# Ends of two layers by token halves, a feed-forward taken half by half, loads moved to SyncE, gates spread by DMA, and value biases folded into the output projections

### What is the reference?

```python
def _L0_xattn_ref(Q, K, V):          # 16 heads of 8, causal within 64 positions
    q, k, v = (z.reshape(B, S, H, d_k).transpose(0, 2, 1, 3) for z in (Q, K, V))
    scores = jnp.where(causal_mask, jnp.einsum('bhqd,bhkd->bhqk', q, k) * scale, finfo.min)
    return jnp.einsum('bhqk,bhkd->bhqd', jax.nn.softmax(scores, -1), v) ...

def _L0_ffn_ref(x, ...):             # 8 experts, each takes its own 128 tokens
    x_attn = xn @ attn_w.T + attn_b + flat
    h = gelu(einsum('mend,edh->menh', xe, w1) + b1); eo = einsum('menh,ehd->mend', h, w2) + b2
    return gelu(eo @ next_w.T + next_b)

def _L1_xattn_ref(query, key, value, Wq, bq, Wk, bk, Wv, bv, Wo, bo):
    q, k, v = query @ Wq.T + bq, key @ Wk.T + bk, value @ Wv.T + bv    # 16 heads of 8
    q = q * cq + _rotate_half(q) * sq_;  k = k * ck + _rotate_half(k) * sk_
    return (softmax(q k^T / sqrt(8)) v) @ Wo.T + bo

def _L1_ffn_ref(x, w_gate, w1_e, w3_e, w2_e, w1_s, w3_s, w2_s):
    # combine: sigmoid scores, 2 of 4 groups, 4 of 16 experts, normalised (tokens x 16)
    g = silu(einsum('th,efh->tef', x, w1_e)); u = einsum('th,efh->tef', x, w3_e)
    return einsum('tef,ehf,te->th', g * u, w2_e, combine) + swiglu(x, w1_s, w3_s, w2_s)

def _L2_xattn_ref(query, key, value):                                  # one head of 128
    return softmax(q k^T / sqrt(128)) @ value

def _L2_ffn_ref(src, ...):           # attention whose values and outputs are mixtures
    v = einsum('bsd,bhse,hedp->bhsp', x, gv, Wv)                       # 2 of 8 experts
    src = _ln(src + einsum('bhsp,bhse,hepd->bsd', o, go, Wo), ln1_g, ln1_b)
    return _ln(src + relu(src @ W1 + b1) @ W2 + b2, ln2_g, ln2_b)

def _L3_xattn_ref(x, y, mask, W_kv, b_kv, W_q, b_q, W_o, b_o):         # 16 heads of 8
    kv = x @ W_kv + b_kv; q = y @ W_q + b_q
    return (softmax(where(mask == 0, -1e20, q k^T / sqrt(8))) v) @ W_o + b_o

def _L3_ffn_ref(x, Wg, bg, w1, b1, w2, b2, w3, b3):
    # each of 16 experts picks 32 tokens by softmax over the tokens; three matrices, relu between
    out = (relu(relu(tok @ w1 + b1) @ w2 + b2) @ w3 + b3) * vals[..., None]
    return zeros.at[bidx, idx].add(out)

for i in range(4):                   # 16 x 64 = 1024 tokens of 128
    x = x + _Li_xattn_ref(_layernorm(x), ctx, ctx)        # layer 3: (ctx, _layernorm(x), mask)
    x = x + _Li_ffn_ref(_layernorm(x))
```

### Which lines change?

- X is loaded in two token halves, and most of the loads that ScalarE issued are issued by SyncE after X and the small tables have landed. The first rotation of keys is taken out of PSUM by ScalarE and done by GpSimd; ScalarE also writes the first values.
- The value biases of the second and fourth layers' attentions are sent through the output projection once (`bo1`, `bo3`), and the values are then plain copies, half of them made in the middle of the attention.
- In the second layer's feed-forward the gates are turned in full precision, stored in DRAM, and spread over the partitions by DMA, in place of the matmuls of `expand`. The lag of the gated sums grows from 4 to 6 chunks.
- The last four or so summands of the second and third layers' sums, and the last two of the fourth's, are added for one token half and then for the other; so is the store of the result.
- The third layer's dense feed-forward (`W1`, `W2`) runs for half 0, then for half 1.
- `keep_busy` issues matmuls whose result nobody reads, in front of several waits of TensorE.

```diff
+GATES_TURNED = 3
 TIE = 1e-37
+FILL = {(3, 0): 7, (4, 0): 4, (5, 0): 12}
 L3_LAG = 5
 HI_ON_ACT = (1, 2, 3)
 OUT_SLOT = 0
...
-            for bb in range(2):
-                sp.dma_start(X[64 * bb:64 * bb + 64, :, :], io["x"][8 * bb:8 * bb + 8].rearrange("t s d -> s t d"))\
-                    .then_inc(ld_x, 16)
+            for p in range(2):
+                for bb in range(2):
+                    at = 8 * bb + 4 * p
+                    sp.dma_start(X[64 * bb:64 * bb + 64, 4 * p:4 * p + 4, :],
+                                 io["x"][at:at + 4].rearrange("t s d -> s t d")).then_inc(ld_x[p], 16)
...
+            for p in range(2):
+                sp.wait_ge(ld_x[p], 32)
+            sp.wait_ge(ld_small, 48)
+            sp.dma_start(ctxV, io["ctxV"]).then_inc(ld_ctxV, 16)
+            sp.dma_start(stage[:, 0:L0W], io["w_l0"]).then_inc(ld_l0, 16)
+            sp.dma_start(rows[:, :], io["rows"].partition_broadcast(P)).then_inc(ld_rows, 16)
             sp.dma_start(wb[:, :], io["wb"]).then_inc(ld_wb, 16)
-            sp.dma_start(sel[:, :, :], io["sel"]).then_inc(ld_sel, 16)
+            sp.dma_start(sel[:, :, :], io["sel"][:, 0:4, :]).then_inc(ld_sel, 16)
             sp.dma_start(differ[:, :, :].bitcast(F32), differ_in[:, :].rearrange("p (q n) -> p q n", q=4))\
                 .then_inc(ld_rank, 16)
             sp.dma_start(beaten[:, :, :].bitcast(mybir.dt.uint16), beaten_in[:, :].rearrange("p (q n) -> p q n", q=4)).then_inc(ld_rank, 16)
             sp.dma_start(bounds[:, :], bounds_in[:, :]).then_inc(ld_rank, 16)
+            for bb in range(2):
+                sp.dma_start(maskI[64 * bb:64 * bb + 64, :, :],
+                             io["mask"][8 * bb:8 * bb + 8].rearrange("t q k -> q t k")).then_inc(ld_mask, 16)
+            for bb in range(2):
+                sp.dma_start(ctxR[64 * bb:64 * bb + 64, :, :],
+                             io["ctx"][8 * bb:8 * bb + 8].rearrange("t s d -> s t d")).then_inc(ld_ctxR, 16)
 
...
+            wait_read(sp, "gt1", 2)
+            sp.dma_start(kept_gates1[:, :], GT1).then_inc(l1_kept, 16)
+            sp.wait_ge(l1_kept, 16)
+            for c in range(8):
+                i = c % len(SPREAD1)
+                if c >= len(SPREAD1):
+                    sp.wait_ge(l1_gated, c - len(SPREAD1) + 1)
+                for j in range(2):
+                    sp.dma_start(SPREAD1[i][64 * j:64 * j + 64, :],
+                                 kept_gates1[2 * c + j, :].partition_broadcast(64)).then_inc(ld_spread1[i], 16)
...
-            sp.wait_ge(x_final, 1)
-            for bb in range(2):
-                sp.dma_start(io["y"][8 * bb:8 * bb + 8].rearrange("t s d -> s t d"), X[64 * bb:64 * bb + 64, :, :])\
-                    .then_inc(stored, 16)
-            sp.wait_ge(stored, 32)
+            for p in range(2):
+                sp.wait_ge(x_final, p + 1)
+                for bb in range(2):
+                    at = 8 * bb + 4 * p
+                    sp.dma_start(io["y"][at:at + 4].rearrange("t s d -> s t d"),
+                                 X[64 * bb:64 * bb + 64, 4 * p:4 * p + 4, :]).then_inc(stored, 16)
+            sp.wait_ge(stored, 64)
...
-            rsqrt(0)
             pool.wait_ge(ld_small, 48)
             settle(pool.tensor_tensor(headcol[:, :], const("headof")[:, 0:HP], const("headof")[:, HP:H], ALU.add))
             pool.wait_ge(ld_ctxT, 16)
             keys(0, 0)
+            rsqrt(0)
+            pool.wait_ge(xn_ready[1], 1)
             keys(0, 1)
             attention_keys(0)
+            by_key = lambda x: x.rearrange("p (b k) -> p b k", k=S)
+            wait_read(pool, "k1a", 2)
+            settle(pool.tensor_tensor(by_key(KT[:, :]), by_key(KT[:, :]), over(const("cos1"), 16), ALU.mult))
+            wait_read(pool, "k1b", 2)
+            settle(pool.tensor_tensor(by_key(KT2), by_key(KT2), over(const("sin1"), 16), ALU.mult))
+            settle(pool.tensor_tensor(KT[:, :], KT[:, :], KT2, ALU.add))
...
+            for t in range(2, T):
+                keys(1, t)
+                if t in (3, 4, 5, 6):
+                    m, c = (t - 3) // 2, ((slice(0, 5), slice(5, 9))[(t - 3) % 2])
+                    pool.wait_ge(ff_hi, FF_PARTS["w1"] + m + 1)
+                    pool.tensor_tensor(w_l1_lo[:, m, c, :], w_l1[:, m, c, :], w_l1_hi[m][:, c, :].bitcast(F32),
+                                       ALU.subtract).then_inc(w1_lo, 1)
...
-            rsqrt(7)
-
-            for p in range(2):
-                pool.wait_ge(xn_ready[p], 8)
-            settle(pool.tensor_tensor(XN[0][:, :, :], XN[1][:, :, :], over(row("ln1_gr"), T), ALU.mult))
-            settle(pool.tensor_tensor(XN[0][:, :, :], XN[0][:, :, :], over(row("ln1_br"), T), ALU.add))
-            pool.tensor_tensor(XN[0][:, :, :], XN[0][:, :, :], over(row("b2_2"), T), ALU.add).then_inc(y1_ready, 1)
+            settle(pool.tensor_tensor(row("ln1_br"), row("ln1_br"), row("b2_2"), ALU.add))
+
+            def by_row(dst, src, name, op):
+
+                return pool.tensor_tensor(dst, src, over(row(name), 4), op)
+
+            y1 = [XN[0][:, 4 * p:4 * p + 4, :] for p in range(2)]
+            rsqrt(7, [0])
+            pool.wait_ge(xn_ready[0], 8)
+            settle(by_row(y1[0], XN[1][:, 0:4, :], "ln1_gr", ALU.mult))
+            rsqrt(7, [1])
+            by_row(y1[0], y1[0], "ln1_br", ALU.add).then_inc(y1_ready, 1)
+            pool.wait_ge(xn_ready[1], 8)
+            settle(by_row(y1[1], XN[1][:, 4:8, :], "ln1_gr", ALU.mult))
+            by_row(y1[1], y1[1], "ln1_br", ALU.add).then_inc(y1_ready, 1)
...
             act.dma_start(ctxT[:, :], io["ctxT"]).then_inc(ld_ctxT, 16)
-            act.dma_start(ctxV, io["ctxV"]).then_inc(ld_ctxV, 16)
-            act.dma_start(rows[:, :], io["rows"].partition_broadcast(P)).then_inc(ld_rows, 16)
-            for bb in range(2):
-                act.dma_start(maskI[64 * bb:64 * bb + 64, :, :],
-                              io["mask"][8 * bb:8 * bb + 8].rearrange("t q k -> q t k")).then_inc(ld_mask, 16)
-            act.dma_start(stage[:, 0:L0W], io["w_l0"]).then_inc(ld_l0, 16)
-            for bb in range(2):
-                act.dma_start(ctxR[64 * bb:64 * bb + 64, :, :],
-                              io["ctx"][8 * bb:8 * bb + 8].rearrange("t s d -> s t d")).then_inc(ld_ctxR, 16)
+            act.wait_ge(ld_small, 48)
...
+            def plain_values(i, n, m):
+
+                name = f"v{i}.{n}"
+                wait_full(act, name, m + 1)
+                for j in range(2):
+                    r = slice(64 * j, 64 * j + 64)
+                    act.activation(VX[i % 3][r, 8 * n + 4 * m:8 * n + 4 * m + 4, :, j, 0:8],
+                                   half(slot(name), m)[r].rearrange("p (b h j d) -> p b h j d", b=4, h=HP, j=2)[:, :, :, j, :],
+                                   ACT.Copy).then_inc(read(name), 1)
...
+            def second_keys(name, out, bias):
+
+                for p in range(2):
+                    wait_full(act, name, p + 1)
+                    act.activation(half(out, p), half(slot(name), p), ACT.Identity, bias=bias).then_inc(read(name), 1)
+
+            def first_values():
+
+                act.wait_ge(ld_ctxV, 16)
+                act.wait_ge(cleared, 8)
+                for j in range(2):
+                    r = slice(64 * j, 64 * j + 64)
+                    ins = act.activation(VX[0][r, :, :, j, 0:8], ctxV[r], ACT.Copy)
+                ins.then_inc(vx_ready, 1)
...
+            for turned, name, o, bv in (("bv", "bo", "bo1", BV[0]), ("bv3", "bo3", "bo3", BV[1])):
+                wait_full(act, turned, 1)
+                act.activation(bv, slot(turned)[:, 0:128], ACT.Copy).then_inc(read(turned), 1)
+                wait_full(act, name, 1)
+                act.activation(row(o), slot(name)[:, 0:128], ACT.Copy).then_inc(read(name), 1)
...
-            dve.wait_ge(ld_x, 32)
-            norm(0, X)
-            dve.wait_ge(ld_small, 48)
             for p in range(2):
-                rope1_cos("k1a", col("bk1"), KT, p)
+                dve.wait_ge(ld_x[p], 32)
+                stats_of(0, X, p)
             for p in range(2):
-                wait_read(dve, "k1a", p + 1)
-                rope1_sin("k1b", col("bk1p"), KT, big[:, 2, :], p, k_ready)
-            dve.wait_ge(ld_ctxV, 16)
-            dve.wait_ge(cleared, 8)
-            for j in range(2):
-                r = slice(64 * j, 64 * j + 64)
-                ins = dve.tensor_copy(VX[0][r, :, :, j, 0:8], ctxV[r])
-            ins.then_inc(vx_ready, 1)
+                scale(0, X, p)
+            scaled(0)
...
-                if c >= 6:
-                    dve.wait_ge(acc_full, ACC_COUNT["l1"] + c - 5)
-                dve.tensor_tensor(HID1[c % 6], SG[c % 2], slot(f"U.{c}"), ALU.mult).then_inc(read(f"U.{c}"), 1)
+                if c >= 8:
+                    dve.wait_ge(acc_full, ACC_COUNT["l1"] + c - 7)
+                dve.tensor_tensor(HID1[c % 8], SG[c % 2], slot(f"U.{c}"), ALU.mult).then_inc(read(f"U.{c}"), 1)
 
             def gated(c):
 
```

(184 more changed lines are left out.)

114 lines of the change are left out of this document (62 added, 52 removed).

### What does the profiler show before the change?

The page is one execution under the profiler, slowest core; times in us unless marked ns, Lnnn a source line. Parts: engine busy times, 40 slices in busy tenths (PEclk is TensorE's granted clock), DMA queues, the critical chain, the costliest instruction groups (busy, mean ns, idle before and its releaser), DMA issues. The chain is left out here.

```text
span 677.7 us, 13338 instructions
## 1 busy us (share of the span) xinstructions
PE 573.1 (85%) x5481; PEld 453.7 (67%) x5481; DVE 485.7 (72%) x820; ACT 234.3 (35%) x425; POOL 318.5 (47%) x286
## 2 busy tenths in 40 slices
PE   3586969679965888899999999999997688779996
PEld 1244834457854466788888888888884524557886
DVE  2997288767466659879797888888664667576764
ACT  0264526633513334022130404040303139375540
POOL 5522244010022258979797979797806258100000
PEclk9887998969985899999999999999998979899999
DMA  9910060000000015989594959586804000008311
GB/s 276 323 23 1 1 245 1 3 0 1 1 0 1 15 17 163 230 176 253 118 261 108 270 114 248 133 219 152 211 13 187 0 1 2 2 3 310 126 63 31
DMA packets 25995, 72.92 MB, mean 108 GB/s; under 512 B 5632, under 2 KB 11504, under 8 KB 25328
## 3 DMA queue, kind: packets, MB, share of 16 engines
q1 hardware_dynamic: 23248, 65.24, 36.2%
q10 hardware_dynamic: 2688, 6.84, 3.3%
HBM read 66.76 MB, written 1.11 MB: 100 GB/s over the span
## 5 line engine op out<-in xcount | busy, mean ns | idle before, releaser
L1744 PEld LDWEIGHTS psum<-stage,big 128*128 128x128 f32 x1280 | 151.7, 192 | 6.8 <-issue 1.6
L1744 PE MATMUL psum<-stage,big 128*128 128x128 f32 x1280 | 154.9, 276 | 1.5 <-DVE big L1411 1.5
L629 POOL TENSOR_TENSOR rstd<-vareps,minus_half 128x4 f32<-128x4 f32 x22 | 23.2, 1054 | 174.8 <-DVE vareps L1027 174.8
L702 POOL TENSOR_TENSOR big<-big 128x512 f32<-128x512 f32 x43 | 55.2, 1283 | 6.5 <-DVE big L1398 6.4
L1398 DVE TENSOR_TENSOR big<-psum,big 128x1024 f32<-128x1024 f32 x43 | 52.4, 1220 | 6.0 <-PE psum L1603 5.4
L1601 PE MATMUL psum<-KX_r,ctxR_sb_r 128*128 128x512 f32 x128 | 54.4, 425 | 0.0
L1603 PE MATMUL psum<-KX_r,PT_r 128*128 128x512 f32 x128 | 50.5, 395 | 0.0
L1602 PE MATMUL psum<-stage_r,PT_r 128*128 128x512 f32 x128 | 50.1, 391 | 0.0
L881 ACT ACTIVATE KX_r<-stage 128x1280 fp32r<-128x1280 f32 x8 | 10.2, 1273 | 100.3 <-DMA stage<-in_w_l 100.3
L1601 PE MATMUL psum<-PT_r,stage_r 128*128 128x512 f32 x100 | 44.0, 440 | 1.0 <-DVE KX L1275 0.5
L933 ACT ACTIVATE PB<-PB,rsum 128x64 f32<-128x64 f32 x128 | 31.5, 335 | 37.4 <-DVE rsum L1390 37.4
(11 more groups left out here) (279 smaller groups left out, 1344.6 us busy)
## 6 DMA issues: line engine op xcount, KB each, us to landing
stage<-in_w_l SPq DMA_DIRECT2D x16, 512.0 KB, 6.2
gate_ring<-kept_outputs SPq DMA_DIRECT2D x32, 256.0 KB, 8.1
VX<-kept_outputs SPq DMA_DIRECT2D x32, 256.0 KB, 4.5
stage<-in_w_l ACTq DMA_DIRECT2D x1, 4224.0 KB, 31.7
OC<-kept_outputs SPq DMA_DIRECT2D x16, 256.0 KB, 9.5
XT<-kept_outputs SPq DMA_DIRECT2D x16, 256.0 KB, 8.6
small<-kept_outputs SPq DMA_DIRECT2D x16, 256.0 KB, 7.9
PB<-kept_outputs SPq DMA_DIRECT2D x16, 256.0 KB, 6.3
```

The lines of the kernel that those rows point to most:

```text
L702: settle(pool.tensor_tensor(yb[:, :, 0:4, :], yb[:, :, 0:4, :], yb[:, :, 4:8, :], ALU.add))
L1744: ins = pe.matmul(ACC[:, 128 * t:128 * t + 128], x[:, 128 * t:128 * t + 128], w, start=first and t % 4 == 0, stop=True, skip_group_check=True)
```

### How fast was the old version?

| | |
|---|---|
| time, median of three (lowest to highest) | 685.27 us (684.52 to 685.34) |
| profiled execution: time; span | 679.6 us; 677.7 us |
| TensorE busy | 573.1 us (85%) |
| VectorE busy | 485.7 us (72%) |
| GpSimd busy | 318.5 us (47%) |
| ScalarE busy | 234.3 us (35%) |
| mean granted clock of TensorE | 0.943 |

### Did it help?

The kernel now needs 3.2% less time.

| | before | after |
|---|---|---|
| median of the timed runs, us | 685.31 (684.52 to 686.05, 4 runs) | 661.75 (656.4 to 662.95, 4 runs) |
| ratio, 95% interval | | 0.9677 [0.9628, 0.9726] |
| profiled execution, us (span) | 679.6 (677.7) | 662.5 (660.7) |
| granted TensorE clock, mean of the span | 0.943 | 0.954 |

The change makes the kernel 3.2% faster.

The account below looks back on a forecast made before the run. TensorE, busiest at 573 of 678 us, was taken to mostly wait for a chain through VectorE or run at half clock where changed. Terms were stated to sum to -23 us from 685.3, giving 662; 650 to 674, 8 times in 10.

Parts of the forecast that it names:

- filler matmuls: Second layer's first feed-forward products and 205 to 216 us: fillers keep TensorE active through waits; half of 8 taken, -4 us.
- The third layer's feed-forward by halves: Third layer's feed-forward: no value additions holding the slot, half 1's matmuls under half 0's normalisation, -6 us.
- The four value-bias jobs on TensorE: Four bias jobs added to the kernel: +1 us.
- Opening: Kernel start: X in halves ahead of the large loads, key rotation moved to ScalarE and GpSimd, -5 us.
- Gate matmuls to DMA: Second layer: 16 gate-expanding matmuls, 4.8 us where TensorE has no gap, become DMA spreads, -5 us.
- VectorE's load: Value biases leave VectorE and half the w_l1 split goes to GpSimd: -3 us.
- ends by halves: Ends by halves let a norm start about 1.3 us earlier in each of two layers: -2.5 us.
- Attention ends: Eight filler matmuls stand in front of each attention's last value product, on a tight path: +3 us.
- value products before the last attention: The third layer's value products, taken out of its feed-forward, return before the last attention: +2 us.
- End: Kernel end: the last sum and the store by halves, -1.5 us.
- The rival: Late gates through DRAM, GpSimd behind, fillers delaying attention ends cost 25 us, giving 687 us; slower given chance 0.05.

### Why was the prediction right: the time held, its reasons only in part?

The kernel took 661.75 us for a forecast of 662, inside 650 to 674, ratio 0.9677 [0.9628, 0.9726]. The main causes are the third layer's feed-forward taken half by half (7.0 us of its stage), two GpSimd instructions moved out of the way at the start of the third layer (6.5 us) and the opening (8.8 us), less 7.0 us that four small jobs on TensorE and a lower clock behind them took back. The first was in the forecast for a half-wrong reason, the second was not in it at all, the opening was priced at 5, and the loss at 1 us. The closeness is luck: misses cancelled. The sum was also added up wrong: the forecast's own terms give -21 us, so 664.3, not the -23 and 662 that it states. The medians lie 23.6 us apart and the two traces 17.0, so 2 us more or less decide nothing.

The kernels with one change ran at other times than the kernel after, when the kernel before took 680.2 and 680.3 us and not 685.3. So small differences between totals below settle nothing, and the reasons rest on the lengths of stages.

**GpSimd's weight split, 6.5 us and not in the forecast.** The forecast put -4 us on filler matmuls that would hold the clock through TensorE's waits, half of what full clock would give back at two places, one of them the start of the third layer. That step failed. With all fillers taken out the kernel took 661.16 us, and the start of the third layer, after a dip to 0.60 over 4 us, ran at clock 0.97: 19.40 us for the stage. What changed there is a line that the forecast passed over: the change lets GpSimd split the third layer's weights (w_qkv, two instructions of 2.88 us) later, the first behind the simple attention's scores and the second behind the gates. In the kernel before they ran beside and ahead of two normalisations. With only the two splits put back, fillers in place, the kernel took 668.47 us, ratio 0.9795 [0.9734, 0.9856], and the stage 25.59 us (before 25.63, after 19.13). Beside the first split VectorE's four scalings take 3.73 us instead of 1.11 (3.68 before). The second stands in GpSimd's own order ahead of the inverse root: with the splits back that root starts at 210.86 us, behind the split's end at 210.75, and in the kernel before 2.9 us behind its input. TensorE idles for both, and its next products run at half clock. The Trainium skill, page "GPSIMD Engine Reference", section "8. Key points", says that GpSimd shares its SBUF interfaces with VectorE, with contention for VectorE instructions in a two-port mode or with two SBUF inputs. The traces show such a hold-up for the scalings (1.11 to 3.73 us); in which mode these ran, they do not show. The half clock was real, and the forecast looked for its cure in TensorE's stream when the late input was the larger part: with the splits back, 2.6 of the 6.5 us are the stretched scalings, 2.6 the delayed root, and 1.3 remain for the clock (0.58 from 199 to 203 us, against 1.00 in after). That division is reckoned, not run. In the kernel before the clock's part is larger: it was at 0.50 from 198 to 216 us, and the columns at 197.79, ahead of the first split, ran at half clock already.

**The third layer's feed-forward by halves, -6 forecast, -7.0 measured.** The size was right and the main reason not borne out. About 4 of the 6 (hidden products at 519.09 us, not near 515) were put down to the 3.60 us of value additions which held a slot ahead of the second half's columns. With those additions still gone and only the order by whole layers put back, the kernel took 667.33 us and the stage 35.01 us, the same as before's 35.03 (after: 28.07). TensorE waits 4.34 us for the second half's normalised rows before it may start on the first half's hidden products, which stand ready, and the 16 products behind the wait take 9.62 us, where two groups of 8 take 3.70 and 3.60. Of the clock, the Trainium skill, page "TensorE: Matmul & The Clock Gate", section "What's actually happening", says that "the default state is throttled, and activity releases the throttle". The trace agrees: the stretch behind the wait was granted 0.74, and 1.00 where the halves alternate. So removing the value additions gave nothing without the order by halves. What their removal is worth alone stays open, for in that kernel the second half's rows also came 1.7 us later in the stage than in the kernel before (9.2 and 7.5 us), behind a sum by halves and a scaling of 2.05 us, not 1.12, beside a GpSimd instruction.

**The four value-bias jobs on TensorE, +1 forecast, cost 6.7 to 7.0 us.** They were priced as small matmuls. They stand in line ahead of the second attention's columns, as a chain of transposition, ScalarE copy, matmul and copy: the columns come 3.7 us later, and the products behind, 3.75 and 3.10 us instead of 1.96 and 1.97, are at half clock. With the same jobs moved behind matmuls of the first layer the second attention's scores start 6.65 us earlier, and the kernel took 655.33 us (655.15 to 655.61; the kernel after 656.4 to 662.95, but the intervals of the two ratios overlap). That the idle time in the chain brought the half clock is likely and not certain: with the loads put back as before, TensorE was as idle in the same chain (busy 1.72 of 4.00 us, against 1.78), its clock stayed at 1.00, and the chain cost 2.8 us. In the kernel after the chain gives back nearly all that the opening won.

**Opening, -5 forecast.** The first scores start 8.8 us earlier, 4.8 of them by loads in halves and in order: with the loads as before the scores start at 20.22 us, not 15.39. But that kernel took 661.99 us in all, no measurable loss: it caught up 4.2 us ahead of the second attention, where its products ran at full clock. The other 3.9 are put down to the key rotation off VectorE, less 0.6 for X landing earlier, by elimination: no run put the rotation back. By the second attention's scores the kernel after was 1.5 us ahead of the kernel before.

**Gate matmuls to DMA, -5 forecast.** The second feed-forward gained 5.0 us, but only 2.2 by this. With the 16 gate matmuls put back, and the shorter lag that goes with them, the stage took 52.46 us against 50.22, and the whole kernel 661.45. The term was sized by busy time, 16 times a duration of 382 ns; but a pair of these takes 0.45 us from its start to the next product's, 0.22 us apiece, about 3.5 us. The third layer's mixtures gained another 3.4 us that no term named; other kernels with the same mixtures gained 0.8 to 3.9, so its size is loose and its cause open. The other 2.8 us of the feed-forward belong with the terms for VectorE's load and for the ends by halves (-3, and about -1.3 of the -2.5, forecast for this layer), and no run separates them.

**Attention ends, +3, and value products before the last attention, +2.** The second and last attention lengthened by 2.0 and 4.2 us. Without fillers they were 1.8 and 1.6 us shorter, so 3.4 us is the price of the filler matmuls. 1.3 us more pass from the layer's last statistics to the last attention's first scores (3.50 before, 4.83 after), where the value products now stand, and another 1.3 of the last attention's 4.2 have no run. Against the 3.4 stand 3 us that fillers gave in the first feed-forward (its second half's statistics at 81.25 us with them, 84.30 without), so they about pay for themselves and no more.

**End, -1.5 forecast.** The time behind the last matmul fell from 6.3 to 4.6 us, but from the last attention's statistics to the end it is 95.93 us before and 95.99 after, so it was given back within the layer. The fillers are not it, or only in small part (95.63 without them); what else took it was not tried.

**The rival** named at 687 us, gates late, GpSimd behind and fillers delaying each attention, came about only in its last part, at 3.4 us: VectorE waits for the spread gates once, 0.8 us. GpSimd did matter, but by where its splits stand, beside VectorE's scalings and ahead of its own inverse root.

### What carries over to other kernels?

Where TensorE runs at half clock, look first for what it idled on: a late VectorE instruction several times its usual length, beside a long GpSimd instruction, is removed by moving the GpSimd work; here filler matmuls didn't do it. Look too at what stands ahead of a small GpSimd instruction in its own order. Small jobs in a chain over two engines are priced by the chain and by the clock that may fall behind it (here 2.8 us with full clock and 7.0 with half), and go where TensorE has other work. Price a matmul that is taken out by the spacing of its group's starts, not by its duration (3.5 against 4.7 us here, and 2.2 measured); and a gain at the start counts only if it is followed, stage by stage, to the end.

### What was not expected of the hardware?

- A small VectorE instruction waits out a GpSimd instruction: 0.17 us, begun at 208.00, became 2.78 beside one from 207.87 to 210.75. The same appears in the kernel after, where an addition of 128x128 that takes 0.29 us alone took 1.97, begun inside GpSimd's instruction (VectorE's timeline, then GpSimd's):

```profile
39.61 1.97 DVE L1199 TENSOR_TENSOR X<-X,ON 128x128 f32<-128x128 f32 x1
```

```profile
39.05 2.38 POOL L718 TENSOR_TENSOR KT<-KT,big 128x1024 f32<-128x1024 f32 x1
```

- Not every VectorE instruction suffers. Of the kernel after's VectorE lines, the first lies ahead of a split from 199.32 to 202.22 us and the others begin inside it: the subtraction from PSUM and the sum over PB keep their 0.69 us.

```profile
198.55 0.69 DVE L1416 TENSOR_TENSOR PB<-psum,mx 128x512 f32<-128x512 f32 x1
199.93 0.69 DVE L1422 TENSOR_REDUCE rsum<-PB 128x4 f32<-128x512 f32 x1 [0.69 <-ACT PB L1008]
...
201.59 0.69 DVE L1416 TENSOR_TENSOR PB<-psum,mx 128x512 f32<-128x512 f32 x1
```

- TensorE can be busy the whole of a stretch and still be granted near half the clock, as a window of the kernel after shows, 6.00 of 6.00 us busy at 0.56. It had been busy 1.78 of the 4.00 us from 79 to 83. The same jobs with the same idle time (1.72 of 4.00 us busy) left the clock at 1.00 when the loads were as before, so equal idle time does not always bring an equal clock.

```profile
86.00:92.00 6.00, 6.00 (x40) 3.59 (x39) 3.22 (x7) 1.43 (x4) 0.24 (x1) 0.56 0.99 384
```
